# A 16-batch attention block on one core: the order of TensorE's work in the second pass

## What was changed

Per tile TensorE runs both halves of the token side in a row (the second half of the tile before, then the first half of this one), then all transposes (turn_back of both halves, turn_attn two tiles ahead, x of the next tile), then the three channel-side matmuls of both channel blocks. The waits for the low part of the attention and for the batch's weights move from ahead of the transposes of x to behind them. VectorE and ScalarE get the same order. No instruction is added or taken out.

```diff
-            def channel_side(i, c):
-                b = i // SB
-                if c == 0:
-                    pe.wait_ge(x2_loaded[i % X_SLOTS], loads(x2_loaded, i))
-                    pe.wait_ge(attnT_lo_ready, i + 1)
-                    if i % SB == 0:
-                        pe.wait_ge(Wc_lo_ready, b + 1)
-                if i >= 1:
-                    pe.wait_ge(z_ready, CM * (i - 1) + c + 1)
-                for t in range(4):
-                    ... transpose of x into q_b[:, c]
-                ... three matmuls into q_b[:, c]
+            def channel_side(i):
+                pe.wait_ge(x2_loaded[i % X_SLOTS], loads(x2_loaded, i))
+                for c in range(CM):
+                    if i >= 1:
+                        pe.wait_ge(z_ready, CM * (i - 1) + c + 1)
+                    for t in range(4):
+                        ... transpose of x into q_b[:, c]
+                pe.wait_ge(attnT_lo_ready, i + 1)
+                if i % SB == 0:
+                    pe.wait_ge(Wc_lo_ready, b + 1)
+                for c in range(CM):
+                    ... three matmuls into q_b[:, c]
...
-            for i in range(NS):
+            for i in range(NS + 1):
                 b = i // SB
                 if i >= 1:
                     token_side(i - 1, 1)
+                if i < NS:
+                    token_side(i, 0)
+                if i >= 1:
                     turn_back(i - 1, 1)
-                if i + 1 < NS:
-                    channel_side(i + 1, 0)
-                if i >= 1:
-                    token_side(i, 0)
-                turn_back(i, 0)
+                if i < NS:
+                    turn_back(i, 0)
                 if i + 2 < NS:
                     turn_attn(i + 2)
-                if i + 1 < NS:
-                    channel_side(i + 1, 1)
                 if b + 1 < B:
                     ... weights, rows, constants of the next batch
+                if i + 1 < NS:
+                    channel_side(i + 1)
-            token_side(NS - 1, 1)
-            turn_back(NS - 1, 1)
...
+            for i in range(NS + 1):                      # ScalarE
-                leaky(i, 0)
+                if i >= 1:
+                    leaky(i - 1, 1)
+                if i < NS:
+                    leaky(i, 0)
                 if i + 2 < NS:
                     copy_attnT(i + 2)
-                if i + 1 < NS:
-                    evict(i + 1, 1)
                 ...
-                leaky(i, 1)
-                if i + 2 < NS:
-                    evict(i + 2, 0)
+                if i + 1 < NS:
+                    evict(i + 1, 0)
+                    evict(i + 1, 1)
...
+            for i in range(NS + 1):                      # VectorE
-                add_x(i, 0)
+                if i >= 1:
+                    add_x(i - 1, 1)
+                if i < NS:
+                    add_x(i, 0)
                 if i >= 1:
                     finish(i - 1, 1)
-                finish(i, 0)
+                if i < NS:
+                    finish(i, 0)
                 if i + 2 < NS:
                     split_attn(i + 2)
                 ...
-                add_x(i, 1)
-            finish(NS - 1, 1)
```

More of the change, by code:

```diff
@@ new lines, in channel_side @@
+                pe.wait_ge(x2_loaded[i % X_SLOTS], loads(x2_loaded, i))
[3 more added lines that the diff above has]
+                    for t in range(4):
+                        xt = ring[:, i % X_SLOTS, t * C + c * P:t * C + (c + 1) * P]
+                        pe.matmul(q_b[:, c, t * P:(t + 1) * P], xt, ident[:, :], is_transpose=True,
+                                  start=(t == 0), stop=False, skip_group_check=True)
@@ new lines, in channel_side @@
+                pe.wait_ge(attnT_lo_ready, i + 1)
+                if i % SB == 0:
+                    pe.wait_ge(Wc_lo_ready, b + 1)
+                for c in range(CM):
+                    W_hi, W_lo = (W[:, b % 2, c * P:(c + 1) * P] for W in (Wc_hi, Wc_lo))
+                    pe.matmul(q_b[:, c, :], W_hi, attnT_hi[:, i % 3, :], start=False, stop=False, skip_group_check=True)
+                    pe.matmul(q_b[:, c, :], W_hi, attnT_lo[:, i % 3, :], start=False, stop=False, skip_group_check=True)
+                    pe.matmul(q_b[:, c, :], W_lo, attnT_hi[:, i % 3, :], start=False, stop=True, skip_group_check=True)\
+                      .then_inc(q_filled, 1)
@@ L646, in _ @@
             constants(0)
-            channel_side(0, 0)
+            channel_side(0)
             pe.wait_ge(neg_ones_ready, 1)
-            token_side(0, 0)
-            channel_side(0, 1)
-            for i in range(NS):
+            for i in range(NS + 1):
                 b = i // SB
@@ L788, in _ @@
             evict(0, 1)
-            evict(1, 0)
-            for i in range(NS):
+            for i in range(NS + 1):
                 b = i // SB
-                leaky(i, 0)
+                if i >= 1:
+                    leaky(i - 1, 1)
+                if i < NS:
+                    leaky(i, 0)
                 if i + 2 < NS:
                     copy_attnT(i + 2)
-                if i + 1 < NS:
-                    evict(i + 1, 1)
                 if b + 1 < B:
```

## What the kernel has to compute

```python
# x: (16, 64, 64, 512) float32
def _L0_conv_ref(x, Wq, bq, Mk, Mv, bv, gamma, beta):   # x here is _gn(x), the group norm of x
    idn = x
    q = jnp.einsum('bhwc,dc->bhwd', x, Wq) + bq
    attn = jnp.einsum('bnc,kc->bnk', q.reshape(b, h * w, c), Mk)
    attn = jax.nn.softmax(attn, axis=1)
    attn = attn / (EPS_L1 + attn.sum(axis=2, keepdims=True))
    out = jnp.einsum('bnk,ck->bnc', attn, Mv) + bv
    mean, var = out.mean(axis=(0, 1)), out.var(axis=(0, 1))
    out = (out - mean) * jax.lax.rsqrt(var + EPS_BN) * gamma + beta
    out = out.reshape(b, h, w, c) + idn
    return jnp.where(out > 0, out, LEAK * out)
x = x + _L0_conv_ref(_gn(x), ...)
```

## Where the time went without the edit

| | before |
|---|---|
| time, median of 3 (lowest to highest) | 1635.63 us (1635.4 to 1636.2) |
| profiled execution: its time, its span | 1634.49 us, 1632.5 us |
| TensorE busy over the span | 1578.8 us (97%) |
| VectorE busy | 1227.3 us (75%) |
| ScalarE busy | 943.6 us (58%) |
| GpSimd busy | 902.9 us (55%) |
| chain of waits, share of TensorE | 93% |
| granted TensorE clock, mean | 0.983 |
| second pass, DMA | 391 GB/s |

### Profiler output for the unedited kernel

How to read it: one execution, slowest core, us unless ns; L and a number is a source line. 1 busy time by engine, 2 the same in 40 slices (tenths; PEclk the granted TensorE clock), 3 DMA queues, 4 the chain that set the end, 5 groups by cost and what they waited for, 6 DMA issues and landing times.

```text
span 1632.5 us, 27913 instructions
## 1 busy us (share of the span) xinstructions
PE 1578.8 (97%) x10008; PEld 1266.5 (78%) x10008; DVE 1227.3 (75%) x2321; ACT 943.6 (58%) x1580; POOL 902.9 (55%) x705
## 2 busy tenths in 40 slices
PE   6999999999999999999879999999999999999997
PEld 6677777777777777776558888888888888888886
DVE  6688888888888888886646767777777767776776
ACT  5666666666666666665425555555555555555554
POOL 0267777777777777778833344334433444344332
PEclk9999999999999999999859999999999999999999
DMA  9666666666666666665626999999999999999994
GB/s 349 209 211 218 225 209 211 226 212 217 216 220 209 216 224 214 212 221 200 231 84 212 390 388 389 391 390 389 394 391 391 396 388 389 399 385 391 392 393 204
DMA packets 94057, 473.42 MB, mean 290 GB/s; under 512 B 10321, under 2 KB 11361, under 8 KB 44769
## 3 DMA queue, kind: packets, MB, share of 16 engines
q1 hardware_dynamic: 93920, 471.65, 78.2%
HBM read 303.83 MB, written 167.77 MB: 289 GB/s over the span
## 4 chain that ended last, share of the span: by engine, by line
PE 93%; issue 2%; DVE 2%; POOL 1%; DMA 1%; ACT 1%; SPq 0%; POOLq 0%; DVEq 0%; ACTq 0%
PE ps L499 20%; PE ps L468 13%; PE ps L632 8%; PE ps L616 7%; PE ps L506 5%; PE ps L604 5%; PE ps L605 4%; PE ps L607 4%; PE ps L606 4%; PE ps L637 4%; PE ps L635 4%; PE ps L636 4%; PE ps L592 3%; PE ps L531 3%; PE ps L524 3%
## 5 line engine op out<-in xcount | busy, mean ns | idle before, releaser
L418 POOL TENSOR_TENSOR stage<-ring,r_bc 128x1024 f32<-128x1024 f32 x128 | 305.4, 2386 | 459.4 <-DVE ps L1035 453.6
L915 DVE BATCH_NORM_STATS2 bnst<-ring 128x6 f32<-128x512 f32 x512 | 316.0, 679 | 56.5 <-ACT ring L698 56.4
L499 PE MATMUL ps<-ring,ATs 128*128 128x512 f32 x768 | 354.0, 597 | 0.6 <-ACT soft L685 0.5
L1035 DVE TENSOR_TENSOR ps<-ps,stage 128x512 f32<-128x512 f32 x256 | 177.8, 695 | 224.3 <-PE ps L607 224.3
L774 ACT ACTIVATE ps<-ps 128x512 f32<-128x512 f32 x256 | 149.0, 582 | 315.6 <-DVE ps L1035 315.6
L1041 DVE TENSOR_TENSOR ring<-ps,ring 128x1024 f32<-128x1024 f32 x256 | 300.4, 1215 | 3.6 <-ACT ps L774 3.6
L698 ACT ACTIVATE ring<-ps 128x1024 f32<-128x1024 f32 x256 | 248.1, 1021 | 54.6 <-PE ps L468 54.2
L468 PE MATMUL ps<-ident,stage 128*128 128x128 f32 x2048 | 246.5, 274 | 10.8 <-DMA stage<-in_x_dram 9.5
L468 PEld LDWEIGHTS ps<-ident,stage 128*128 128x128 f32 x2048 | 228.3, 141 | 12.9 <-issue 5.7
L499 PEld LDWEIGHTS ps<-ring,ATs 128*128 128x128 f32 x768 | 136.0, 190 | 124.0 <-issue 122.4
L768 ACT ACTIVATE stage<-ps,Tcol,rstd 128x512 f32<-128x512 f32 x256 | 199.6, 780 | 37.8 <-PE ps L637 23.2
(11 more groups left out here) (147 smaller groups left out, 2692.0 us busy)
## 6 DMA issues: line engine op xcount, KB each, us to landing
stage<-in_x_dram SPq DMA_DIRECT2D x128, 1024.0 KB, 5.1
ring<-in_x_dram SPq DMA_DIRECT2D x128, 1024.0 KB, 9.8
out_dram<-ring SPq DMA_DIRECT2D x128, 1024.0 KB, 7.4
attn_spill<-attn SPq DMA_DIRECT2D x128, 256.0 KB, 2.2
attn<-attn_spill SPq DMA_DIRECT2D x128, 256.0 KB, 9.9
ring<-in_L_conv_Wq_dram SPq DMA_DIRECT2D x1, 1024.0 KB, 8.4
ring<-in_L_conv_Mk_dram SPq DMA_DIRECT2D x1, 256.0 KB, 5.2
ring<-in_L_conv_Mv_dram SPq DMA_DIRECT2D x1, 256.0 KB, 4.3
```

What stands on the lines that cost most here:

```text
L418: pool.tensor_tensor(xr[:, i % 2, :, :], xt, r_bc[:, b % 2, :].unsqueeze(1).to_broadcast([P, 4, CC]), ALU.mult).then_inc(xr_ready, 1)
L499: pe.matmul(bank, ATs[:, par, c, :], ring[:, n % X_SLOTS, c * ST:(c + 1) * ST], start=(c == 0), stop=False, skip_group_check=True)
L915: ins = dve.bn_stats(bnst[:, s // SB % 2, c, s % SB, :], ring[:, s % X_SLOTS, c * ST:(c + 1) * ST])
```

## Timing with the edit

New time over old: 0.9652, so faster.

| | before | after |
|---|---|---|
| time, median (lowest to highest) | 1635.54 us (1631.55 to 1636.2) | 1578.18 us (1576.49 to 1580.01) |
| ratio to before, 95% interval | | 0.9652 (0.9639 to 0.9665) |
| span of the profiled execution | 1632.5 us | 1574.6 us |
| from the first store to the end | 768.8 us | 713.9 us |
| mean distance of the 116 x loads of the second pass | 6.05 us | 5.61 us |

A forecast was written before the change was run, and what follows sets the result against it. The prediction took TensorE to bound the second pass: 0.47 us a tile over 127 tiles, some 59 us, gives its floor of 1577 us. DMA might give part back, so likeliest 1584 us, range 1574 to 1608 us.

The forecast's parts named there:

- TensorE sets the second pass: Second pass: TensorE's 6.02 us tile sets the time, with 0.32 us lost before x's transposes and 0.24 at the first token matmul.
- The low part is wanted a whole round after it was made: Channel side: the attention's low part is wanted only behind eight more transposes, taking the 0.32 us wait off the path.
- the joins have over 2 us: Token side: each VectorE join can end during transposes and channel matmuls, over 2 us, removing the 0.24 us wait.
- A tile gains 0.32 + 5/8 x 0.24 = 0.47 us: Second pass: both waits go, the second already filled in 3 of 8 tiles; some 59 us over 127 tiles.
- TensorE's floor: Whole kernel: 1577 us, the time if TensorE alone set the pace after both waits went.
- DMA may give part back: Second-pass loads and stores: a 5.56 us tile would want 424 GB/s; about 1600 us at 391 GB/s, 1582 at 400.
- the slower kernel: Second-pass DMA: denser requests cut the rate to some 365 GB/s, ending near 1642 us; slower by over 0.2% given 0.07.
- The tiles loaded ahead carry it: Second-pass DMA: eight tiles loaded ahead and the last eight, which load nothing, carry much of the extra demand.

## Looking back

### Why the prediction was right

The main cause of the measured outcome: in the second pass TensorE stood still twice per tile for VectorE, and in the new order what it waits for is made 2 to 5 us before it is wanted. An ordinary tile fell from 6.02 to 5.44 us, and the kernel from 1635.5 to 1578.2 us.

- *TensorE sets the second pass, and loses 0.32 us ahead of the transposes of x and 0.24 us at the first token matmul.* This held. With nothing changed but the place of the first wait, in the old order, a tile lost just those 0.32 us (6.02 to 5.70) and the kernel took 1600.3 us, while the second wait stayed (21.8 us in 500, against 21.4). The rest of the order took the second one: 5.70 to 5.44 us, and 1600.3 to 1578.2 us. It isn't the grouping of like instructions: with the groups broken up and VectorE's and ScalarE's new order kept, the kernel took 1580.3 us.
- *The low part is wanted a whole round after it was made, and the joins have over 2 us.* This held too: 5.1 us of slack for the low part, over 2 us for each join. It is the order that gives it, not the place of the wait: in the new order with the wait put back ahead of the transposes the kernel took 1577.6 us.
- *A tile gains 0.32 + 5/8 x 0.24 = 0.47 us, 59 us in all.* The loads show 0.44 us a tile, 0.03 less. The missing part lies in the three tiles of a batch that hold the next batch's matmuls. From one turn_attn to the next the five other tiles went from 6.02 to 5.44 us, 0.58 us less where the sum has 0.56; the three went from 6.03, 6.04 and 6.17 us to 5.68, 5.88 and 6.12, so they gained 0.35, 0.16 and 0.05 us where the sum counts the first wait's 0.32 for each. Those matmuls had already filled part of the first wait too. The 3 us ahead of the first store, which nobody forecast and of which about half is the clock that rose earlier (0.99 granted from 850 to 860 us, 0.84 before; an estimate), made up for it: that the 1577 us named as TensorE's floor came within 1.2 us of the result is in part luck.
- *DMA may give part back: 1600 us with a ceiling of 391 GB/s, 1582 at 400, likeliest 1584.* This term was sized too large, and it is what separates 1584 from the measured 1578. The 391 GB/s were what the kernel before asked for in 6.05 us a tile, not what DMA could give: it moved 408 GB/s in the kernel with the wait alone moved, and 420 GB/s after the change, each at a DMA share of 1.01 or 1.02. A share of 1.0 was there at all three rates, so it couldn't tell the limit. The sum had slips as well, which didn't decide it: it counts 279 MB ahead of the last tile, where the trace of before has some 285 MB, and by its own 706 us a rate of 400 GB/s gives 1584 us, not 1582, and the 365 GB/s of the slower kernel 1651 us, not 1642. The way named towards a slower kernel, denser requests that lower the rate, didn't happen either: the rate rose.
- *The tiles loaded ahead carry it.* The trace agrees: the landing time of a load grew from 9.4 to 20.3 us over the pass, and no wait on TensorE's or VectorE's side was put down to a load. Before, it rose from 8.3 to 10.2 us and stayed there. A kernel with fewer tiles ahead wasn't tried.

The Trainium skill's HBM Reference, section Specifications (TRN2), says that a core streaming alone measures about 425 GB/s, bounded by its 16 DMA engines. The trace agrees with the rate: 420 GB/s for loads and stores together, with the landing times growing. What bounds it no run here shows.

The Trainium skill's Perfetto Trace Analysis, section Optimization Strategy, tells the reader to take the engine that is most contended, find its gaps, see which instruction ends each, and make that one start sooner or end faster. The trace agrees: both gaps closed when VectorE's instructions came earlier against the TensorE work that wants them, with as many instructions as before (27913).

### What to carry to other kernels

When an engine is 97% busy and its list still has a fixed gap per round, write down the loop behind the gap: what it waits for, what that waits for, and how much work of its own lies between. Here, with the first wait already moved, 1.57 us of list ahead of the waiting weight load stood against 1.98 us of VectorE and the step back to TensorE, which cost 0.24 us; putting all of the other work of the round between a producer and its consumer made the same dependencies free. Then judge DMA by whether landing times grow from round to round, not by a busy share of 1.0.

### What the runs showed of the hardware that was not expected

- The DMA share is no gauge of how much room is left: it read 1.01 at 391 GB/s and at 408 GB/s and 1.02 at 420 GB/s. In the first two the landing time of a load stayed at 10 us; only at 420 GB/s did it keep growing.
- Changing between transposes and matmuls costs TensorE nothing that shows: with three times as many changes the loads stood 0.009 us per tile further apart.
- Twenty transposes in a row, 2.2 us of each 5.44 us tile, left the granted clock at 1.00, its level of 2.4 GHz, in every stretch of the second pass shown. The Trainium skill's TensorE: Matmul & The Clock Gate, Part 4: PE-mode transpose, says that transposes don't count as TensorE activity as matmuls do; by that rule a slower clock was to be looked for, and no run here shows one, with matmuls for the remaining 3.2 us of each tile.
- The wait for VectorE ahead of L632 is put down to "issue" in the profile, with no releaser. Only the order of the program and VectorE's end, 0.08 us earlier, told what it was; with that wait alone moved behind the transposes, the 22.5 us in 500 that stood there were gone.
